# Attention row maxima carried to the score operand by an identity matmul and a ScalarE copy in place of a transfer, with the engines' step lists ordered anew

## Chip, cores and metric

One Trainium2 chip, eight cores, one launch. Each core works on 4 of 32 images and no core talks to another. The metric is the device time of the slowest core, in microseconds (us).

## The reference, cut to what matters

Five layers run over x of shape (32, 32, 32, 64): a windowed attention with a feed-forward part, a gated pair layer, a self-attention over the 1024 tokens of an image, a mixture of 32 experts that choose tokens, then the attention below, and a router over 8 experts at the end. The change is in the last attention; the steps of all layers stand in new places.

```python
def _L3_attn_ref(x, Wq, bq, Wk, bk, Wv, bv):
    TEMP = (2 * 64) ** 0.5
    q = jnp.einsum('bnf,of->bno', x, Wq) + bq
    k = jnp.einsum('bnf,of->bno', x, Wk) + bk
    v = jnp.einsum('bnf,of->bno', x, Wv) + bv
    scores = jnp.einsum('bnf,bmf->bnm', q, k) / TEMP
    alpha = jax.nn.softmax(scores, axis=-1)
    return jnp.einsum('bnm,bmf->bnf', alpha, v)

x = layer0(x); x = layer1(x)
t = to_tokens(x)
t = t + L2_attn(_ln_t(t))
t = t + L2_ffn(_ln_t(t), ...)
t = t + _L3_attn_ref(_ln_t(t), ...)
t = t + L3_ffn(_ln_t(t), ...)
```

## The kernel before, in words

A core holds its 4 images in SBUF. The program has six stages (`setup`, `blocks`, `attend`, `pool`, `qkv`, `route`), each a function that returns named steps for each engine. In what order an engine runs the steps is written out by hand in the table `ORDER`, one list per engine: "tensor" is TensorE (PE), "vector" VectorE (DVE), "scalar" ScalarE (ACT), "gpsimd" GpSimd (POOL), "sync" the queue SP. A line "qkv: score 1 4" is step `score` of stage `qkv` for image 1, tile 4. `walk` emits the steps in that order, and each step begins with waits on semaphores. So an engine never passes a step whose wait isn't met: whatever stands behind it in its list waits too.

Stage `qkv` (`stage_attend_qkv`, L1517) treats an image's 1024 tokens as 8 tiles of 128 queries. f32 values are carried as two f16 parts, a high and a low one. For tile g of image n the steps are, with the engine that runs them:

- `range` (PE, `rank` L1754): two matmuls of high parts give 128 x 1024 rough scores in one pair of PSUM banks, of which there is only one pair, so `rank` waits until the maximum before it is taken (L1759). `range` (DVE, `take_max` L1625) takes their negated row maxima, 128 x 1 in f16, into `nmax`.
- `row` (SP, L1581): a transfer of 256 bytes turns that column of 128 values into 128 values of row C of the operand `qm` (L1586). The low part of the queries is copied into rows 0 to C-1 of `qm` by the step `copy` (L1576). `kl` has a row of ones at the same place.
- `score` (PE, L1766): 16 matmuls of 128 x 128 give the scores less the row maximum. They go into one of two PSUM slots, `ps_s[:, g % 2]`, turned: keys on partitions. The step waits for `max_rowed` of its tile and for the exponentials of tile g - 2, which used the same slot (L1776).
- `score` (ACT, L1667) is the exponential into `pr`; `cut` (ACT, L1675) makes its high part `prh`; `cut` (POOL, L1694) its low part `prl`. Their ring has 4 places.
- `weigh` (PE, L1786): 23 matmul steps with the values; `final` (DVE, L1632) divides and adds to the tokens after every second tile.

Ahead of the tiles an image goes through `norm` (DVE, ACT and POOL in turn) and five `proj` steps: PE projects, ACT takes the high part, DVE the low part, and each piece waits for the one before, as images 1 to 3 share one bank. The second batch of the expert layer (`pool: ... 1`, `spread 2`, `spread 3`) is threaded through images 0 and 1 of this stage, and the norms of `route` through images 1 to 3. At the end stand `route: turn` (router logits of images 0 and 1 on PE), `gate` (18 small DVE steps) and `mix` (ACT and DVE).

`constants` (POOL, L1700) sets the constant rows of `qm`, `kl`, `vh` and `vl`. In stage `setup`, `scale` (DVE) waits for four transfers, `bias` for seven others, `join` for one. In `blocks`, `norm 0 0` (DVE) needs the first image only.

Of the kernel before, what the change touches and what calls it, by code (L numbers as in the profile page):

```python
# [1810 lines left out]
def stage_route(net, d):  # L1811
# [217 lines left out]
    def tensor(pe):  # L2029
# [40 lines left out]
        blocks: shift 1 0, shift 1 1, score 1 2, score 1 3, turn 1 0, turn 1 1, shift 1 2, shift 1 3, norm 3 4, weigh 1 0  # L2070
        blocks: weigh 1 1, turn 1 2, turn 1 3
        setup: feed 4, feed 5
        blocks: weigh 1 2, weigh 1 3, wide 0 3, norm 3 7, score 2 0, wide 0 4, merge 1 0, wide 0 5, wide 0 6, wide 0 7
        blocks: score 2 1, merge 1 1, shift 2 0, shift 2 1, wide 0 8, turn 2 0, score 2 2, score 2 3, turn 2 1, gate 0 0
        blocks: gate 0 1, weigh 2 0, weigh 2 1, gate 0 2, shift 2 2, shift 2 3, gate 0 3, score 3 0, score 3 1, turn 2 2
        blocks: turn 2 3, gate 0 4, shift 3 0, weigh 2 2, weigh 2 3, wide 1 3, shift 3 1, wide 1 4, score 3 2, gate 0 7
        blocks: shift 3 2, gate 0 8, wide 1 5, wide 1 6, wide 1 7, score 3 3, shift 3 3, merge 2 0, wide 1 8, merge 2 1
        blocks: turn 3 0, gate 1 0, turn 3 1, gate 1 1, weigh 3 0, weigh 3 1, turn 3 2, turn 3 3, gate 1 2, gate 1 3
        blocks: weigh 3 2, weigh 3 3, wide 2 3, gate 1 4, wide 2 4, wide 2 5, gate 1 7, merge 3 0, gate 1 8, wide 2 6
# [544 lines left out]
```

## Time and profile before

| | us |
|---|---|
| median of 3 runs | 432.67 (429.6 to 446.49) |
| the profiled execution's own time | 433.39 |
| its span, first to last instruction, slowest core (core 7) | 431.6 |
| spans of the eight cores | 422.2 to 431.6 |
| busy in that span: PE / DVE / ACT / POOL | 309.4 / 325.3 / 283.6 / 242.2 |
| stage `qkv`, from its first maximum to the end of its last `cut` | 284.0 to 389.2 |

The rows further down are from that one execution, on core 7. Times in them are us from the first instruction. "Idle before" is time in which the engine had nothing running ahead of that instruction, with what ended it.

### The profile page before, as it was taken

To read this page: it belongs to the slowest core of one execution; us is meant where nothing else is said; L and a number is where in the kernel's file an instruction comes from. 1 tells how busy PE (TensorE), PEld (TensorE's weight loads), DVE (VectorE), ACT (ScalarE), POOL (GpSimd) and SP (SyncE) were. 2 spreads that over 40 slices of the span, in tenths; PEclk is the share of its full clock that TensorE was granted. 3 is DMA by queue.
4 is the path that set the end of the run, shared out by engine and by line. 5 is a ranking of instruction groups with operands and counts; after the bars stand their busy time and mean duration, and the time that the engine had idled before them with its cause. 6 is when DMAs were issued, how large, how long until landed. Compare 5 with 4: busy or idle time off the path is not lost.

```text
span 431.6 us, 10382 instructions; the slowest of 8 cores (422.2 to 431.6 us)
## 1 busy us (share of the span) xinstructions
PE 309.4 (72%) x4296; PEld 216.9 (50%) x4296; DVE 325.3 (75%) x569; ACT 283.6 (66%) x479; POOL 242.2 (56%) x188
## 2 busy tenths in 40 slices
PE   0448687778577658788869793668889699996661
PEld 0324454365265534455657383336777577883210
DVE  2698765745654777798979998789779788778893
ACT  1444658934845538869975762357685869896994
POOL 8555323123275774656188113313547997996796
PEclk9999879768987768999998996589999999999997
DMA  7622432310000110110101010000100000000011
GB/s 177 162 55 54 111 88 67 82 50 2 0 2 3 50 24 2 26 50 2 26 2 27 2 27 12 2 12 13 29 15 3 14 2 14 3 2 2 2 50 49
DMA packets 13257, 14.17 MB, mean 33 GB/s; under 512 B 7124, under 2 KB 8473, under 8 KB 13210
## 3 DMA queue, kind: packets, MB, share of 16 engines
q1 hardware_dynamic: 10616, 8.10, 8.0%
q10 hardware_dynamic: 2594, 5.41, 4.9%
q8 instruction: 34, 0.56, 0.5%
q14 instruction: 13, 0.11, 0.1%
HBM read 7.33 MB, written 1.05 MB: 19 GB/s over the span
## 4 chain that ended last, share of the span: by engine, by line
PE 34%; DVE 26%; ACT 19%; issue 7%; POOL 7%; DMA 5%; ACTq 0%; POOLq 0%; DVEq 0%
ACT f_mixed_s L1995 5%; DVE a_nmax L1630 4%; DVE a_exl L1030 4%; PE banks L138 2%; DVE work_xT L149 2%; PE banks L807 2%; POOL work_rstd L103 2%; PE banks L1762 2%; DVE work_xc L84 2%; POOL work_hl L124 2%; PE banks L1780 2%; ACT a_ex L1063 2%; DMA a_qm<-a_nmax 2%; PE banks L1782 2%; PE banks L826 2%
## 5 line engine op out<-in xcount | busy, mean ns | idle before, releaser
L103 POOL TENSOR_TENSOR work_rstd<-work_ss,nhalf 128x8 f32<-128x8 f32 x28 | 50.0, 1786 | 75.2 <-DVE work_ss L97 74.9
L1698 POOL TENSOR_TENSOR a_prl<-a_pr,a_prh 128x896 f16<-128x896 f32 x32 | 61.2, 1922 | 31.0 <-ACT a_prh L1678 30.9
L1630 DVE TENSOR_REDUCE a_nmax<-banks 128x1 f16<-128x1024 f32 x32 | 39.2, 1224 | 9.5 <-PE banks L1762 8.7
L1673 ACT ACTIVATE a_pr<-banks 128x1024 f32<-128x1024 f32 x32 | 32.3, 1020 | 8.8 <-PE banks L1782 8.8
L124 POOL TENSOR_TENSOR work_hl<-work_xn,work_hl 128x504 f16<-128x504 f32 (+1 forms) x18 | 21.7, 1206 | 28.4 <-ACT work_hl L116 28.4
L1030 DVE TENSOR_TENSOR a_exl<-a_ex,a_exh 128x1024 f16<-128x1024 f32 x28 | 36.4, 1327 | 1.5 <-ACT a_exh L1070 1.2
L1780 PE MATMUL banks<-a_qx,a_kh 128*128 128x128 f16 x256 | 32.8, 224 | 2.1 <-DMA a_qm<-a_nmax 2.1
L1782 PE MATMUL banks<-a_qm,a_kl 128*128 128x128 f16 x256 | 32.7, 223 | 0.0
L1063 ACT ACTIVATE a_ex<-banks,shift 128x1024 f32<-128x1024 f32 x28 | 30.4, 1106 | 3.3 <-PE banks L1120 2.3
L1678 ACT ACTIVATE a_prh<-a_pr 128x896 f16<-128x896 f32 x32 | 30.0, 948 | 0.5
L138 PE MATMUL banks<-half_consts,work_hl 128*128 128x128 f16 x224 | 19.5, 239 | 14.7 <-POOL work_hl L124 11.7
L1119 PE MATMUL banks<-work_xT 128*128 128x512 f16 x64 | 25.1, 393 | 6.0 <-ACT a_ex L1063 5.3
L1780 PEld LDWEIGHTS banks<-a_qx,a_kh 128*128 128x128 f16 x256 | 25.4, 100 | 5.2 <-DMA a_qm<-a_nmax 3.7
L1995 ACT ACTIVATE f_mixed_s<-banks,f_gates 128x64 f32<-128x64 f32 x128 | 26.9, 499 | 0.9 <-PE banks L362 0.9
L138 PEld LDWEIGHTS banks<-half_consts,work_hl 128*128 128x128 f16 x224 | 15.4, 107 | 21.8 <-issue 11.0
L1782 PEld LDWEIGHTS banks<-a_qm,a_kl 128*128 128x128 f16 x256 | 25.6, 100 | 1.5 <-issue 0.3
L91 ACT ACTIVATE work_sq<-work_xc 128x512 f32<-128x512 f32 x28 | 17.5, 625 | 12.6 <-DVE work_xc L84 12.6
L149 DVE COPY work_xT<-banks 128x1024 f16<-128x1024 f16 x24 | 16.5, 688 | 12.0 <-PE banks L138 11.7
L1120 PE MATMUL banks<-work_xT,a_xTb 128*128 128x512 f16 x64 | 25.1, 392 | 0.0
L110 POOL TENSOR_TENSOR work_xn<-work_xc,work_rstd 128x512 f32<-128x512 f32 x22 | 24.0, 1090 | 1.4
L1800 PE MATMUL banks<-a_vl,a_prh 128*128 128x65 f16 x224 | 24.0, 192 | 0.0
L1799 PE MATMUL banks<-a_vh,a_prh 128*128 128x65 f16 x224 | 24.0, 195 | 0.0
(266 smaller groups left out, 1166.9 us busy)
## 6 DMA issues: line engine op xcount, KB each, us to landing
staged<-in_experts_dram ACTq DMA_DIRECT2D x8, 256.0 KB, 4.2
staged<-in_experts_dram ACTq DMA_DIRECT2D x4, 512.0 KB, 3.5
bl_km<-qk_high SPq DMA_DIRECT2D x32, 32.0 KB, 2.4
a_xTb<-work_xT SPq DMA_DIRECT2D x8, 128.0 KB, 2.3
out_dram<-tokens SPq DMA_DIRECT2D x4, 256.0 KB, 2.2
bl_qg<-qk_high SPq DMA_DIRECT2D x12, 64.0 KB, 2.0
tokens<-in_x_dram SPq DMA_DIRECT2D x2, 256.0 KB, 6.3
tokens<-in_x_dram ACTq DMA_DIRECT2D x2, 256.0 KB, 9.0
```

The source lines that it names most:

```text
L103: nc.gpsimd.tensor_tensor(w["rstd"], w["ss"], nhalf, ALU.pow).then_inc(ln["rstd"], 1)
L124: engine.tensor_tensor(w["hl"][:, :, low:low + n], x[:, :, 0:n], w["hl"][:, :, high:high + n], ALU.subtract).then_inc(ln["pair"], 1)
L138: last = nc.tensor.transpose(bank[:, g * P:(g + 1) * P], w["hl"][:, g, 0:2 * C], ident16)
L1030: nc.vector.tensor_tensor(exl[:, k], exps(at), exh[:, k], ALU.subtract).then_inc(low, 1)
L1063: nc.scalar.activation(exps(at), ps_s[:, m % 2], ACT.Exp, bias=shift[:]).then_inc(exped, 1)
L1630: nc.vector.tensor_reduce(nmax[:, g:g + 1], ps_a, AX.X, ALU.max, negate=True).then_inc(maxed, 1)
L1673: nc.scalar.activation(pr[:, g % RING], ps_s[:, g % 2], ACT.Exp).then_inc(exped, 1)
L1678: nc.scalar.activation(prh[:, g % RING], pr[:, g % RING, 0:P * SPLIT], ACT.Copy).then_inc(high, 1)
L1698: nc.gpsimd.tensor_tensor(prl[:, r], pr[:, r, 0:P * SPLIT], prh[:, r], ALU.subtract).then_inc(low, 1)
L1780: nc.tensor.matmul(out, kh[h][:, keys], qx[h][:, queries], start=True, stop=False, skip_group_check=True)
L1782: last = nc.tensor.matmul(out, kl[h][:, keys], qm[h][:, queries], start=False, stop=True, skip_group_check=True)
L1995: ins = nc.scalar.activation(mixed_s[:, h, e, g // 2], ps_e[:, g % BANKS, C * e:C * e + C], ACT.Identity, scale=gates[q][h][:, g, e:e + 1])
```

## The change

The column of maxima is written into column C of a 128 x 65 tile of zeros. A matmul of it with an identity puts the 128 maxima on partition C of a PSUM tile, and ACT copies that row into `qm`. The PSUM tile lies in the slot that the tile's scores will use. PE and ACT so have a new step `row` for each of 32 tiles, SP has none any more, and the lists of all engines are ordered anew.

```diff
-    nmax = sb("a3_nmax", [P, NT], F16)
     sb = Room(nc, net.rooms["qkv_set"])
...
+    nmax = Room(nc, net.rooms["qkv_top"])("a3_nmax", [P, NT, C + 1], F16)
...
-    def row_count(n, g, lag=0):
-
-        return 16 * ((NT // RING) * n + (g - lag) // RING + 1)
+    def turned_max(g):
+        return ps_s[0:C + 1, g % 2, 0:P]
     def past(n, g, lag):
         return NT * n + g >= lag
...
             sp.wait_ge(proj_high, piece_count(n, PROJ, k))
             sp.dma_start(qm[h][0:C, half_of(k)], qx[h][0:C, half_of(k)]).then_inc(copied[h], 16)
-        def row(n, g):
-            h = n % 2
-            if not past(n, g, 1):
-                sp.wait_ge(set_up, 4)
-            sp.wait_ge(maxed, count(n, g))
-            sp.dma_start(qm[h][C:C + 1, P * g:P * g + P], nmax[:, g:g + 1]).then_inc(max_rowed[g % RING], 16)
-
-        return {"copy": copy, "row": row}
+        return {"copy": copy}
     def vector(dve):
         def proj_low_part(n, k):
...
                 take_turned(nc, ln, n1, w, turn_bank(n))
         def take_max(n, g):
-            h = n % 2
             dve.wait_ge(ranged, count(n, g))
             if past(n, g, NT):
-                dve.wait_ge(max_rowed[g % RING], row_count(n, g, NT))
-            nc.vector.tensor_reduce(nmax[:, g:g + 1], ps_a, AX.X, ALU.max, negate=True).then_inc(maxed, 1)
+                dve.wait_ge(max_turned, count(n, g, NT))
+            else:
+                dve.wait_ge(set_up, 4)
+            nc.vector.tensor_reduce(nmax[:, g, C:C + 1], ps_a, AX.X, ALU.max, negate=True).then_inc(maxed, 1)
         def final(n, p):
             h = n % 2
...
             act.wait_ge(exped, count(n, g))
             nc.scalar.activation(prh[:, g % RING], pr[:, g % RING, 0:P * SPLIT], ACT.Copy).then_inc(high, 1)
-        return {"norm": norm, "proj": proj_high_part, "score": score, "cut": cut}
+        def row(n, g):
+            act.wait_ge(max_turned, count(n, g))
+            if not past(n, g, 1):
+                act.wait_ge(set_up, 4)
+            nc.scalar.activation(qm[n % 2][C:C + 1, P * g:P * g + P], turned_max(g)[C:C + 1],
+                                 ACT.Copy).then_inc(max_rowed, 1)
+
+        return {"norm": norm, "proj": proj_high_part, "score": score, "cut": cut, "row": row}
     def gpsimd(pool):
         def norm(n, step):
...
         def constants():
             pool.wait_ge(net.t_ready["t"], B)
+            nc.gpsimd.memset(nmax[:], 0.0)
             for h in range(2):
                 nc.gpsimd.memset(vh[h][:, :, C:C + 1], 1.0)
                 ins = nc.gpsimd.memset(vf[h][:, :, C:C + 1], 1.0)
...
                                         stop=True)
             last.then_inc(ranged, 1)
+        def turn_max(n, g):
+            pe.wait_ge(maxed, count(n, g))
+            if g == 0:
+                pe.wait_ge(proj_low, PROJ)
+            if past(n, g, 2):
+                pe.wait_ge(exped, count(n, g, 2))
+            nc.tensor.matmul(turned_max(g), nmax[:, g], net.ident16, start=True, stop=True,
+                             skip_group_check=True).then_inc(max_turned, 1)
+
         def score(n, g):
             h = n % 2
-            pe.wait_ge(max_rowed[g % RING], row_count(n, g))
+            pe.wait_ge(max_rowed, count(n, g))
             if not past(n, g, 1):
                 pe.wait_ge(set_up, 4)
             if g == 0:
...
-    max_rowed = [sem(f"a3_max_rowed{r}") for r in range(RING)]
+    max_turned, max_rowed = sem("a3_max_turned"), sem("a3_max_rowed")
...
     "tensor": """
...
         pool: hidden 1
-        qkv: score 0 7, range 1 1, weigh 0 4, weigh 0 5
+        qkv: weigh 0 4, range 1 1, score 0 6, score 0 7, weigh 0 5
         pool: expert 1
-        qkv: score 1 0
-        pool: diagonal 1
-        qkv: range 1 2, score 1 1
-        pool: spread 2, spread 3
-        qkv: range 1 3, weigh 0 6, weigh 0 7, range 1 4, score 1 2, range 1 5, weigh 1 0, range 1 6, score 1 3, norm 2 5
-        qkv: score 1 4, proj 2 0, weigh 1 1, score 1 5, range 1 7, score 1 6, proj 2 1, proj 2 2, weigh 1 2, weigh 1 3
-        qkv: score 1 7, proj 2 3, weigh 1 4, weigh 1 5, range 2 0, range 2 1, proj 2 4, weigh 1 6, range 2 2, weigh 1 7
-        qkv: range 2 3, score 2 0, norm 3 5, range 2 4, score 2 1, score 2 2, proj 3 0, range 2 5, score 2 3, weigh 2 0
-        qkv: proj 3 1, range 2 6, score 2 4, proj 3 2, weigh 2 1, score 2 5, proj 3 3, range 2 7, weigh 2 2, weigh 2 3
-        qkv: range 3 0, proj 3 4, score 2 6, range 3 1, score 2 7, range 3 2, weigh 2 4, weigh 2 5, range 3 3, score 3 0
-        qkv: score 3 1, range 3 4, weigh 2 6, weigh 2 7, range 3 5, score 3 2, score 3 3, range 3 6
+        qkv: row 1 0, range 1 2, score 1 0
+        pool: diagonal 1, spread 2
+        qkv: range 1 3, weigh 0 6, row 1 1
+        pool: spread 3
+        qkv: weigh 0 7, score 1 1, row 1 2, row 1 3, range 1 4, score 1 2, score 1 3, range 1 5, weigh 1 0, norm 2 5
+        qkv: row 1 4, row 1 5, range 1 6, proj 2 0, score 1 4, weigh 1 1, range 1 7, proj 2 1, score 1 5, row 1 6
+        qkv: weigh 1 2, weigh 1 3, row 1 7, proj 2 2, score 1 6, score 1 7, proj 2 3, weigh 1 4, weigh 1 5, range 2 0
+        qkv: proj 2 4, weigh 1 6, range 2 1, row 2 0, score 2 0, range 2 2, weigh 1 7, row 2 1, row 2 2, range 2 3
+        qkv: score 2 1, score 2 2, range 2 4, row 2 3, weigh 2 0, norm 3 5, score 2 3, row 2 4, range 2 5, proj 3 0
+        qkv: weigh 2 1, range 2 6, proj 3 1, row 2 5, score 2 4, range 2 7, proj 3 2, score 2 5, proj 3 3, row 2 6
+        qkv: weigh 2 2, range 3 0, proj 3 4, score 2 6, range 3 1, weigh 2 3, row 2 7, row 3 0, range 3 2, score 2 7
+        qkv: score 3 0, range 3 3, row 3 1, weigh 2 4, weigh 2 5, score 3 1, range 3 4, weigh 2 6, row 3 2, row 3 3
+        qkv: weigh 2 7, score 3 2, score 3 3, range 3 5, row 3 4
         route: turn 0 0
-        qkv: score 3 4, weigh 3 0, weigh 3 1, score 3 5, range 3 7
+        qkv: weigh 3 0, weigh 3 1, row 3 5, range 3 6, score 3 4, score 3 5, range 3 7
         route: turn 1 0
-        qkv: score 3 6
+        qkv: weigh 3 2, row 3 6, row 3 7
         route: turn 0 1
-        qkv: weigh 3 2, weigh 3 3
+        qkv: score 3 6, score 3 7
         route: turn 1 1
-        qkv: score 3 7, weigh 3 4, weigh 3 5, weigh 3 6, weigh 3 7
+        qkv: weigh 3 3, weigh 3 4, weigh 3 5, weigh 3 6, weigh 3 7
...
     "vector": """
-        setup: start, scale
+        setup: start
         blocks: norm 0 0, norm 0 1
-        setup: join
+        setup: scale, bias, join
...
     "scalar": """
...
-        qkv: score 0 7, score 1 0, cut 0 7, score 1 1, cut 1 0, cut 1 1, norm 2 1, norm 2 4, score 1 2, score 1 3
-        qkv: score 1 4, cut 1 2, proj 2 0, score 1 5, cut 1 3, proj 2 1, cut 1 4, norm 3 1, proj 2 2, cut 1 5, score 1 6
-        qkv: cut 1 6, proj 2 3, score 1 7, cut 1 7
...
+        qkv: row 0 7, score 0 6, cut 0 6, row 1 0, score 0 7, row 1 1, score 1 0, cut 0 7, cut 1 0, norm 2 1, row 1 2
+        qkv: score 1 1, cut 1 1, norm 2 4, row 1 3, score 1 2, row 1 4, score 1 3, cut 1 2, cut 1 3, proj 2 0, row 1 5
+        qkv: score 1 4, cut 1 4, proj 2 1, row 1 6, score 1 5, cut 1 5, norm 3 1, proj 2 2, row 1 7, score 1 6, cut 1 6
+        qkv: proj 2 3, row 2 0, score 1 7, cut 1 7
         route: norm 0 0
-        qkv: proj 2 4, norm 3 4, score 2 0, cut 2 0, score 2 1, cut 2 1, proj 3 0, score 2 2, score 2 3, proj 3 1
-        qkv: cut 2 2
+        qkv: proj 2 4, row 2 1, score 2 0, cut 2 0, norm 3 4, row 2 2, score 2 1, cut 2 1, row 2 3, score 2 2, row 2 4
+        qkv: score 2 3, proj 3 0, cut 2 2
         route: norm 1 0
-        qkv: proj 3 2, cut 2 3
+        qkv: proj 3 1, cut 2 3, proj 3 2, row 2 5, score 2 4, proj 3 3, cut 2 4
         route: norm 0 2
-        qkv: proj 3 3, score 2 4, cut 2 4, score 2 5, cut 2 5, score 2 6
+        qkv: row 2 6, score 2 5, cut 2 5, row 2 7, score 2 6, cut 2 6
         route: norm 1 2
-        qkv: cut 2 6, score 2 7, cut 2 7, proj 3 4, score 3 0, cut 3 0, score 3 1, cut 3 1, score 3 2, score 3 3, cut 3 2
-        qkv: cut 3 3
-        route: turn 0 0
-        qkv: score 3 4, score 3 5, cut 3 4, cut 3 5
+        qkv: row 3 0, score 2 7, cut 2 7, row 3 1, score 3 0, row 3 2, score 3 1, cut 3 0, cut 3 1, proj 3 4, row 3 3
+        qkv: score 3 2, row 3 4, score 3 3, cut 3 2, cut 3 3
+        route: turn 0 0, norm 2 0
+        qkv: row 3 5, score 3 4, row 3 6, score 3 5, cut 3 4, cut 3 5
         route: turn 1 0
-        qkv: score 3 6, cut 3 6, score 3 7, cut 3 7
+        qkv: row 3 7, score 3 6, cut 3 6, score 3 7, cut 3 7
...
     "gpsimd": """
...
+        qkv: constants
         attend: far 3 3, far 3 6
         pool: norm_sumsq 0, norm_apply 0, norm_cut 0
         attend: near 3 2
-        pool: norm_sumsq 1, norm_apply 1, norm_cut 1
-        qkv: constants
-        pool: norm_sumsq 2, norm_apply 2, norm_cut 2, norm_sumsq 3
+        pool: norm_sumsq 1, norm_apply 1, norm_cut 1, norm_sumsq 2, norm_apply 2, norm_cut 2, norm_sumsq 3
...
     "sync": """
...
         pool: mask_cut 0
-        qkv: copy 0 0, copy 0 1, row 0 0, row 0 1, row 0 2, row 0 3, row 0 4
+        qkv: copy 0 0, copy 0 1, copy 1 0, copy 1 1
         pool: mask_cut 1
-        qkv: row 0 5, row 0 6, row 0 7, row 1 0, copy 1 0, copy 1 1, row 1 1, row 1 2, row 1 3, row 1 4, row 1 5, row 1 6
-        qkv: row 1 7, copy 2 0, copy 2 1, row 2 0, row 2 1, row 2 2, row 2 3, row 2 4, copy 3 0, row 2 5, row 2 6
-        qkv: copy 3 1, row 2 7, row 3 0, row 3 1, row 3 2, row 3 3, row 3 4, row 3 5, row 3 6, row 3 7
+        qkv: copy 2 0, copy 2 1, copy 3 0, copy 3 1
         route: start
```

`nmax` gets a room of its own behind the operands. In the list of DVE, `bias` stood behind `weights 0` before. The lists of DVE and POOL, and those of all engines for the stages ahead of `qkv`, change otherwise by steps that trade places with others near them; the lists of PE and ACT for the first tiles of `qkv` take in their `row` steps in the same way as shown for the later ones.

## Rows read from the trace of the kernel before

**Rows 1.** Windows: stretch, length, busy PE, PEld, DVE, ACT, POOL; granted clock, DMA

```profile
180.00:265.00 85.00, 67.44 (x1121) 49.30 (x1117) 77.78 (x111) 61.23 (x72) 43.03 (x37) 0.96 0.07 18
...
284.00:389.20 105.20, 91.45 (x1604) 76.15 (x1604) 83.84 (x151) 81.22 (x101) 74.06 (x43) 0.98 0.06 10
...
350.40:389.20 38.80, 36.86 (x666) 31.54 (x663) 30.02 (x57) 35.80 (x43) 35.34 (x21) 1.00 0.05 6
```

**Rows 2.** Costliest groups, part 5 of the page: the steps of a tile

```profile
L1698 POOL TENSOR_TENSOR a_prl<-a_pr,a_prh 128x896 f16<-128x896 f32 x32 | 61.2, 1922 | 31.0 <-ACT a_prh L1678 30.9
...
L1630 DVE TENSOR_REDUCE a_nmax<-banks 128x1 f16<-128x1024 f32 x32 | 39.2, 1224 | 9.5 <-PE banks L1762 8.7
...
L1673 ACT ACTIVATE a_pr<-banks 128x1024 f32<-128x1024 f32 x32 | 32.3, 1020 | 8.8 <-PE banks L1782 8.8
...
L1678 ACT ACTIVATE a_prh<-a_pr 128x896 f16<-128x896 f32 x32 | 30.0, 948 | 0.5
```

**Rows 3.** Waits between 284 and 395: us in total, times, longest

```profile
PEld banks L1780 <- DMA a_qm<-a_nmax: 3.7, 4, 1.4
```

**Rows 4.** Tile nmax: the transfer of a row, from issue to landing

```profile
DMA to landing us min/median/max: 2.7/2.8/4.2
```

**Rows 5.** Chain that ended last: start, length, what

```profile
304.76 4.21 DMA a_qm<-a_nmax
...
382.52 3.55 DMA a_qm<-a_nmax
...
395.13 5.58 ACT f_mixed_s L1995 x28
```

**Rows 6.** Timeline of ACT, its smallest operations: start, length

```profile
13.58 0.31 ACT L262 ACTIVATE wa<-banks 64x192 f16<-64x192 f32 x1
...
389.13 0.20 ACT L1983 ACTIVATE f_e<-f_dl 128x16 f32<-128x16 f32 x1
```

**Rows 7.** Timeline of PE around the second expert batch

```profile
317.96 0.22 PE L1780 MATMUL banks<-a_qx,a_kh 128*128 128x128 f16 x1
...
318.94 0.55 PE L1486 MATMUL banks<-idents,f_outs 128*96 128x64 f32 x4
...
322.52 0.39 PE L1497 MATMUL banks<-f_rows_part,mask_parts 96*128 96x64 f16 x8 [0.91 <-DVE tokens L1348]
...
324.87 0.19 PE L1801 MATMUL banks<-a_vh,a_prl 128*128 128x65 f16 x1
...
325.01 0.60 PE L1762 MATMUL banks<-a_kh,a_qx 128*128 128x512 f16 x2
```

**Rows 8.** Timeline of ACT, images 1 and 2

```profile
328.43 0.63 ACT L116 ACTIVATE work_hl<-work_xn 128x504 f16<-128x504 f32 x1 [3.79 <-POOL work_xn L110]
...
341.63 0.58 ACT L1655 ACTIVATE a_kh<-banks 128x512 f16<-128x512 f32 x1
...
352.32 1.02 ACT L1673 ACTIVATE a_pr<-banks 128x1024 f32<-128x1024 f32 x1
```

**Rows 9.** Timeline of DVE, images 0 to 2

```profile
319.53 0.29 DVE L1340 TENSOR_TENSOR f_rows_out<-banks,w2b 96x128 f32<-96x128 f32 x1 [0.64 <-PE banks L1486]
...
320.42 1.23 DVE L1630 TENSOR_REDUCE a_nmax<-banks 128x1 f16<-128x1024 f32 x1
...
342.25 0.68 DVE L1600 SCALAR_TENSOR_TENSOR a_kl<-banks,a_kh 64x512 f16<-64x512 f32 x1 [1.35 <-ACT a_kh L1655]
```

**Rows 10.** Timelines of DVE and POOL near the start

```profile
9.92 0.29 DVE L294 TENSOR_SCALAR su_wc<-su_wc 65x64 f32<-65x64 f32 x1 [7.45 <-DMA su_twice<-const_twice_dram]
...
13.61 1.66 POOL L103 TENSOR_TENSOR work_rstd<-work_ss,nhalf 128x8 f32<-128x8 f32 x1 [3.44 <-DVE work_ss L97]
...
27.42 1.23 DVE L510 SCALAR_TENSOR_TENSOR qk_low<-banks,qk_high 128x1024 f16<-128x1024 f32 x1
```

**Rows 11.** Timeline of POOL in `pool`, where the constants come

```profile
216.13 2.03 POOL L103 TENSOR_TENSOR work_rstd<-work_ss,nhalf 128x8 f32<-128x8 f32 x1 [8.98 <-DVE work_ss L97]
```

More of the change, by code:

```diff
@@ L1803, in weigh @@
             last.then_inc(weighed, 1)
-        return {"norm": norm, "proj": project, "range": rank, "score": score,
+        return {"norm": norm, "proj": project, "range": rank, "row": turn_max, "score": score,
                 "weigh": weigh}
@@ L2070 @@
[L2070 to L2079, printed above, removed]
-        blocks: wide 2 7
+        blocks: norm 2 7, merge 0 0
@@ L2107 @@
+        pool: norm_turn 1, logits 0 0, logits 0 1
+        attend: weigh 3 0, weigh 3 1, score 3 2, score 3 3, score 3 4, score 3 5, score 3 6, weigh 3 2
+        pool: turn 0
+        attend: score 3 7, weigh 3 3
+        pool: gather 0
+        attend: weigh 3 4, weigh 3 5, weigh 3 6, weigh 3 7
         pool: hidden 0, expert 0, diagonal 0, spread 0, spread 1, norm_turn 2, norm_turn 3, logits 1 0, logits 1 1
         qkv: norm 0 5, proj 0 0, proj 0 1, proj 0 2, proj 0 3, norm 1 5, range 0 0, proj 1 0, proj 0 4, range 0 1
-        qkv: range 0 2, proj 1 1, score 0 0, score 0 1, range 0 3, score 0 2, proj 1 2, proj 1 3, range 0 4, weigh 0 0
+        qkv: range 0 2, row 0 0, row 0 1, proj 1 1, score 0 0, score 0 1, range 0 3, proj 1 2, row 0 2, row 0 3
@@ L2197 @@
         blocks: gate 3 8
-        attend: far 2 2, low 0 5, low 0 6
+        attend: far 2 2, high 0 5, low 0 5, low 0 6
         blocks: last 3 0
@@ L2227 @@
         pool: max 1
-        qkv: proj 0 0, proj 0 1, proj 0 2, proj 0 3, norm 1 5, range 0 0, range 0 1, proj 1 0, proj 0 4, range 0 2
-        pool: prob 1, top 1, rest 1
-        qkv: proj 1 1, range 0 3, proj 1 2
-        pool: mask 1
-        qkv: proj 1 3, range 0 4
-        pool: turn 1, mask_cut 1, gather 1
-        qkv: range 0 5, final 0 0, range 0 6, range 0 7, final 0 1, proj 1 4, range 1 0
+        qkv: proj 0 0, proj 0 1, proj 0 2, proj 0 3, norm 1 5, range 0 0
+        pool: prob 1
@@ L2235 @@
+        qkv: range 0 1, proj 1 0, proj 0 4, range 0 2
+        pool: top 1, rest 1
+        qkv: proj 1 1
+        pool: mask 1
+        qkv: range 0 3, proj 1 2, range 0 4, proj 1 3
+        pool: turn 1
+        qkv: range 0 5, final 0 0
+        pool: gather 1
+        qkv: range 0 6, range 0 7, proj 1 4, final 0 1, range 1 0
         pool: hidden 1
-        qkv: range 1 1, final 0 2
-        pool: expert 1, diagonal 1
+        qkv: range 1 1
+        pool: mask_cut 1, expert 1
         qkv: range 1 2
+        pool: diagonal 1
@@ L2275 @@
-        pool: load 3, load 4
-        blocks: norm 1 7, shift 0 2, shift 0 3
+        setup: take 2
+        blocks: norm 1 2
+        pool: load 2
+        blocks: norm 0 7
+        pool: weights 2
+        blocks: norm 1 4
+        pool: load 3
+        blocks: norm 2 2
+        pool: load 4
+        blocks: shift 0 0, shift 0 1
         pool: weights 3, weights 4
-        blocks: turn 0 2, turn 0 3, norm 2 4, windows 0 1
+        blocks: turn 0 0, turn 0 1, shift 0 2, norm 3 0, norm 1 7, shift 0 3, turn 0 2
@@ L2292 @@
+        pool: weights 5, weights 6
+        blocks: shift 1 0, shift 1 1, wide 0 0, turn 1 0, turn 1 1
+        pool: load 7
+        blocks: shift 1 2, shift 1 3, turn 1 2, wide 0 2, norm 3 4
+        setup: take 4
+        blocks: wide 0 3, turn 1 3
+        setup: take 5
+        pool: load 8
+        blocks: norm 3 7, windows 1 1, wide 0 4, wide 0 5, wide 0 6, wide 0 7
         pool: weights 7
-        blocks: wide 0 4, wide 0 5, wide 0 6, wide 0 7
+        blocks: shift 2 0, shift 2 1, wide 0 9
```

287 lines of the change are left out of this document (143 added, 144 removed).

## Prediction, made before the changed kernel ran

> **What bounds the kernel now.** I read the windows first, then the costliest groups, the waits of stage `qkv`, the tile of the maxima, the chain of waits, and last the timelines of PE, ACT, DVE and POOL. The windows [rows 1] show that no engine rules the whole stage: in the 105.2 us from 284.0 to 389.2 PE is busy 91.5, DVE 83.8, ACT 81.2 and POOL 74.1. In the last 38.8 us of it, from 350.4, three are nearly full at once: PE 36.9, ACT 35.8, POOL 35.3. What ACT is given there, it pays for; ahead of it ACT has 24.0 - 3.0 = 21 us to spare.
>
> One tile goes round the engines: range on PE, maximum on DVE (1.22 us), row, score on PE, exponential (1.02) and cut (0.95) on ACT, low part on POOL (1.92), weigh on PE [rows 2]. The scores take PE about 0.9 us (the first matmul at 317.96, the next step at 318.94), a range 0.6, a weigh about 0.8 [rows 7].
>
> The transfer of a row lands 2.7 to 4.2 us after its issue [rows 4], but hardly anyone waits for it: PE did so 4 times, 3.7 us in all [rows 3], since each row is issued well ahead of its score. The chain that ended last has two of the 32 transfers, 4.21 and 3.55 us, and behind them the mixes of `route`, which begin at 395.13 [rows 5].
>
> **Part 1, the transfer goes.** After the maximum come a matmul of 65 x 128, the copy on ACT and two semaphores. The matmul is of the size of one of the score's (16 in 0.9 us, so 0.06 us of PE, 0.22 to its end [rows 7]), 32 of them 1.9 us in a stage where PE idles 13.7. The trace has no copy of 1 x 128 on ACT. Its neighbours are 0.20 us (128 x 16) and 0.31 (64 x 192 from PSUM) [rows 6]; I take 0.25, so 32 x 0.25 = 8.0 us of ACT, between 6.4 and 9.9. From maximum to score it makes about 0.8 us, 2 to 3 less than the transfer, where nothing else is waited for.
>
> These rows already say that the copies cost more where ACT is full. "VectorE: DVE Perf Modes" of the Trainium skill, in its section on the TRN2 errata, gives a ScalarE operation from PSUM a fixed 172 cycles beside its elements, at 1.2 GHz. That speaks against moving a row of 128 numbers to ACT: an estimate by it is (172 + 128) / 1200 = 0.25 us, 8.0 us in all, nearly all of it fixed; no operation of this shape is in the trace. The sum would be the same by it.
>
> **Part 2, the row becomes a step that three engines wait at.** This is the part that costs. PE's `row g` waits for its maximum and for the exponential of g - 2; ACT's `row g` waits for PE; PE's `score g` waits for ACT. The transfer stood in SP's queue, where nothing was held up behind it. Now a row that isn't ready holds up all that its engine has listed behind it.
>
> Up to PE's expert step of the second batch, at 316.3, I followed the new lists with the durations of [rows 2, 7] and came out even, to 0.3 us. From there:
>
> (a) ACT's list reads row 1 0, score 0 7, row 1 1, score 1 0, cut 0 7. PE has row 1 1 only behind score 1 0, diagonal 1, spread 2, range 1 3 and weigh 0 6. With score 1 0 done at about 319.25 there follow diagonal 0.45, DVE's product and two small steps behind it 0.85 (from 319.53 to the maximum at 320.42 [rows 9]) until spread 2 may run, spread 0.4, range 0.45, weigh 0.8: row 1 1 at 322.3, its copy done at 322.8. ACT ended exponential 0 7 at 319.3 and stands 3.3 us, with the exponential of 1 0 ready behind the row. Then exponential 1 0 to 323.85, cut 0 7 to 324.7, POOL to 326.65, weigh 0 7 to 327.5, score 1 1 to 328.4. Before, weigh 0 7 and score 1 1 were both done with the last matmul at 324.87 [rows 7]. That is +3.5.
>
> (b) From there to the end of ACT's proj 2 3: 18.6 us by the new lists, against 342.21 - 324.87 = 17.3 [rows 7, 8]. PE has rows 1 2 and 1 3, and 1 4 and 1 5, side by side. The second waits for an exponential that ACT runs only after its copy of the first: turn 0.2, copy 0.25, exponential 1.05, some 1.5 us of idle PE for each pair. What they cost is partly paid by a gap that goes: ACT stood 3.79 us for POOL's norm [rows 8], and the norm's wait now lies beside the others. +1.3.
>
> (c) Call the end of proj 2 3 p. DVE's low part is done at p + 0.75 (0.68 [rows 9]), range 2 0 at p + 1.4, its maximum at p + 2.7, range 2 1 at p + 3.15, and only then comes PE's row 2 0; its copy is done at p + 3.75. ACT stands 3.5 us, with exponential 1 7, ready for long, behind it. Then exponential 1 7 p + 4.8, cut 5.7, POOL 7.6, weigh 1 7 8.4, row 2 1 with its copy 9.0, exponential 2 0 10.05, score 2 1 11.5 and its exponential done at p + 12.75. Before it was 352.32 + 1.02 - 342.21 = 11.13 [rows 8]. +1.6. Together 3.5 + 1.3 + 1.6 = +6.4 at the exponential of 2 1.
>
> (d) From there to the last cut: 35.9 us before, ACT idle 3.0 of the 38.8 in that window [rows 1]. Added: 13 rows at 0.25 make 3.2, the square of `route: norm 2 0` listed earlier 0.6, and five waits of ACT at rows that PE has behind other steps: 2 4 (behind score 2 3, 0.8), 2 7 (behind weigh 2 3, 0.8), 3 2 (behind weigh 2 6, which waits for POOL, 2.4), 3 4 (0.6) and 3 6 (behind score 3 5 and weigh 3 2, 2.0), 6.6 in all. Of the old idle 1.9 goes with them. 3.2 + 0.6 + 6.6 - 1.9 = +8.5.
>
> So the last cut moves by 6.4 + 8.5 = +14.9, from 389.2 to 404.1. The low part, the gates and the mixes start from it, and the 36.4 us from 395.13 to the end have the same steps: +14.9 at the end.
>
> **Part 3, constants and queues.** Setting `nmax` to zero is one more operation of POOL; POOL stands 8.98 us ahead of 216.13 for DVE [rows 11], close behind the new place, which hides it. Were that cover gone, it would cost a microsecond at most, less than one low part (1.92). SP's early copies of image 1 delay only `mask_cut 1`'s transfers behind projections that are done by then: nothing. The maximum's new wait, for the turn of eight tiles before, is met long ahead.
>
> **Part 4, the other stages anew.** DVE runs norm 0 0 ahead of `scale`, whose transfers it stood 7.45 us for at 9.92; POOL's first power, at 13.61, had stood 3.44 for DVE [rows 10]. It can start some 2.5 us earlier and the low part of the first queries, at 27.42, with it. Against that, `bias`, which waits for seven transfers, now stands ahead of `join`. I take -2.5, between 0 and -4. For the rest of `blocks` and `attend` I take 0: in 180 to 265 DVE is busy 77.8 of 85.0 [rows 1] and neighbours trading places take nothing off it. Its bounds are -4 and +4.
>
> **The sum.** The profiled execution took 433.39, 0.72 above the median of 432.67. 433.4 - 2.5 + 14.9 = 445.8; less the 0.7, 445 on the median's scale. With the bounds (copies 0.20 to 0.31, start 0 to -4, the rest 4 either way) its own range is 438 to 453.
>
> **The rivals.**
> 1. Faster: the transfers are what holds the stage. For it: the chain has two, 4.21 and 3.55 [rows 5]; with 0.8 for each it would be 7.8 - 1.6 = 6.2 shorter, and with the start at its best, -4: 433.4 - 10.2 = 423.2. It decides if the new lists put every turn early enough that ACT never stands at a row. Against it: PE waited 3.7 us in all [rows 3], and the lists at (a) and (c).
>
> By "SBUF — State Buffer" of the Trainium skill, on the setup-cost knee, each transfer costs some 2 us whatever its size, mostly for completion; the landing times [rows 4] agree and lie above it. Taken by itself, 32 x 2 = 64 us an estimate would have gone; the waits that the trace shows allow a tenth of it.
>
> 2. No change: the waits at the rows don't come, or fall into idle time. ACT has 24.0 us of it from 284 to 389.2 [rows 1]. Were PE at each turn half a microsecond to one earlier than in my walk, and ACT that much later, only the 3.2 of copies in the full stretch and two of the paired rows at 0.75 would be left: 433.4 - 2.5 + 3.2 + 1.5 = 435.6. For it: a walk of 100 steps by mean durations errs. Against: in (a) and (c) the order is fixed by the lists, not by tenths.
>
> 3. The change not doing what it says, rows still by transfer, can't be: SP has no such step left.
>
> **Chances.** Two per cent, 8.65 us, is about what a measurement of this kernel can tell from no change: 424.0 and 441.3 are the limits. The forecast gets 0.50, of it 0.05 below 441.3; rival 2 gets 0.32, of it 0.02 above; rival 1 gets 0.18, of it 0.03 above 424.0. Faster 0.15, same 0.05 + 0.30 + 0.03 = 0.38, slower 0.47. The range of 427 to 453 leaves out most of rival 1 and a little above the forecast's own end.
>
> **What would show it.** The queue's transfers of `nmax` are gone, and ACT has 32 new operations of about 0.25 us. If I am right, ACT stands over 3 us ahead of the copies of rows 1 1 and 2 0, PE about 1.5 between paired turns, the last cut ends near 401.6 (404.1 less the start's 2.5), and the distance from there to the end is as before. If ACT's idle time ahead of the copies sums to under 3 us, rival 2 or 1 holds. If norm 0 0's power on POOL doesn't start before 13.6, the start's gain is wrong. A copy of over 0.31 us would make part 1 too small.

## The result, and the profile after

| | ratio to the kernel before (95%) | median, us |
|---|---|---|
| changed kernel | 1.0475 (1.0427 to 1.0523) | 453.2 |
| kernel before, beside it | | 431.39 |

The medians are over all executions; the ratios leave out those in which one die ran longer at a lower clock. The change costs 4.75%, some 20.5 us. The timeline of core 7, the slowest in both profiles, shows that this is the sum of two larger numbers of opposite sign. Four points of it:

| core 7, us | before | after | shift |
|---|---|---|---|
| first maximum of `qkv` | 284.0 | 272.8 | -11.2 |
| end of the last `cut` | 389.2 | 405.5 | +16.3 |
| first mix of `route` | 395.1 | 414.7 | +19.6 |
| end of the span | 431.6 | 451.2 | +19.6 |

So the early stages gained 11.2 us, stage `qkv` lost 27.5 from its first maximum to its last cut, and the stretch behind it, to the first mix, another 3.3. The other cores agree on the stage: from first maximum to last cut the eight take 103.6 to 107.4 us before and 132.2 to 133.4 after. Here is the tile of the maxima in the kernel after (L1623 is L1630 of before), to be held against [rows 4]. The transfers are gone; 32 matmuls and the memset of POOL have come.

```profile
L1623 DVE TENSOR_REDUCE a_nmax<-banks x32: 1206/1226/1228, 272.8 to 393.8; 128x1 f16<-128x1024 f32 x32
...
L1773 PE MATMUL banks<-half_consts,a_nmax x32: 216/219/314, 277.4 to 396.6; 128*65 128x128 f16 x32
L1703 POOL MEMSET a_nmax<- x1: 963/963/963, 196.1 to 196.1; 128x520 f16 x1
```

Next, the waits between 272 and 400, as in [rows 3] (total, times, longest). L1677 is ACT's copy, L1666 its exponential, L1773 PE's turn, L1790 the score, L1805 the weigh.

```profile
ACT a_qm L1677 <- PE banks L1773: 26.8, 14, 4.3
...
PE banks L1773 <- ACT a_pr L1666: 10.5, 7, 1.5
PEld banks L1790 <- ACT a_qm L1677: 8.1, 9, 1.7
...
PE banks L1805 <- POOL a_prl L1698: 4.2, 2, 4.0
```

Where PE had waited 3.7 us for transfers, ACT now stands 26.8 us ahead of its copies, and PE 10.5 ahead of its turns, seven times exactly 1.5. The four largest waits of ACT are those of rows 1 1, 1 2, 2 0 and 2 1, in its timeline (start, length, idle before):

```profile
313.58 0.27 ACT L1677 ACTIVATE a_qm<-banks 1x128 f16<-1x128 f32 x1 [3.26 <-PE banks L1773]
...
321.45 0.27 ACT L1677 ACTIVATE a_qm<-banks 1x128 f16<-1x128 f32 x1 [4.35 <-PE banks L1773]
...
345.31 0.27 ACT L1677 ACTIVATE a_qm<-banks 1x128 f16<-1x128 f32 x1 [3.40 <-PE banks L1773]
...
352.70 0.27 ACT L1677 ACTIVATE a_qm<-banks 1x128 f16<-1x128 f32 x1 [4.13 <-PE banks L1773]
```

In the windows of the same kernel (columns as in [rows 1]) the granted clock, third from the right, falls in three stretches (in the second it is 0.51 from 350 to 357; ahead of them, from 279 to 285, it is 0.50 too), where the kernel before has 0.98 over the stage.

```profile
316.00:326.00 10.00, 6.75 (x64) 5.98 (x65) 4.29 (x7) 4.33 (x8) 7.84 (x6) 0.50 0.01 2
...
345.00:357.00 12.00, 6.79 (x67) 5.26 (x65) 6.03 (x10) 6.22 (x10) 6.45 (x5) 0.72 0.01 2
...
400.00:416.00 16.00, 13.68 (x152) 11.03 (x150) 9.73 (x30) 6.00 (x14) 8.64 (x6) 0.50 0.00 1
```

0.50 is 1.2 GHz of 2.4. What PE did ahead of the first fall stands in its timeline, the first lines below: it idled 3.97 us for POOL's low part, and then the f32 matmuls of weigh took 0.69 us the pair, the score's 0.31 each (0.22 in [rows 7]) and the range 1.06 (0.60).

```profile
317.75 0.69 PE L1805 MATMUL banks<-a_vf,a_pr 128*128 128x65 f32 x2 [3.97 <-POOL a_prl L1698]
319.40 0.30 PE L1790 MATMUL banks<-a_qx,a_kh 128*128 128x128 f16 x1
...
322.91 0.28 PE L1773 MATMUL banks<-half_consts,a_nmax 128*65 128x128 f16 x1 [1.50 <-ACT a_pr L1666]
322.99 1.06 PE L1763 MATMUL banks<-a_kh,a_qx 128*128 128x512 f16 x2
```

### The profile page after: what moved, and what is told of

The parts are those of the page before. It is cut to its first block, busy times and chain, and to the rows that moved or that the text cites. A ratio compares the mean times of both kernels' runs of the same rounds, so it can differ in the third digit from the quotient of the medians.

```text
span 451.2 us, 10486 instructions; the slowest of 8 cores (441.6 to 451.2 us)
## 1 busy us (share of the span) xinstructions
PE 323.4 (72%) x4328; PEld 226.3 (50%) x4328; DVE 326.5 (72%) x569; ACT 295.0 (65%) x511; POOL 243.9 (54%) x189
## 4 chain that ended last, share of the span: by engine, by line
PE 38%; ACT 22%; DVE 20%; POOL 9%; issue 6%; DMA 2%; ACTq 1%; POOLq 0%; DVEq 0%
ACT f_mixed_s L2005 5%; DVE a_exl L1030 4%; PE banks L1790 3%; PE banks L1792 3%; PE banks L1763 3%; POOL work_rstd L103 3%; ACT a_pr L1666 3%; POOL work_hl L124 2%; PE banks L138 2%; DVE work_xc L84 2%; DMA su_fc<-in_fc_dram 2%; DVE work_xT L149 2%; PE banks L1805 2%; PE banks L807 2%; ACT work_hl L116 2%
## 5 line engine op out<-in xcount | busy, mean ns | idle before, releaser
L1698 POOL TENSOR_TENSOR a_prl<-a_pr,a_prh 128x896 f16<-128x896 f32 x32 | 60.2, 1892 | 58.0 <-ACT a_prh L1671 58.0
L1623 DVE TENSOR_REDUCE a_nmax<-banks 128x1 f16<-128x1024 f32 x32 | 39.2, 1224 | 20.1 <-PE banks L1763 19.6
L1790 PE MATMUL banks<-a_qx,a_kh 128*128 128x128 f16 x256 | 36.9, 238 | 5.2 <-ACT a_qm L1677 5.1
L1666 ACT ACTIVATE a_pr<-banks 128x1024 f32<-128x1024 f32 x32 | 32.8, 1024 | 7.5 <-PE banks L1792 4.5
L1792 PE MATMUL banks<-a_qm,a_kl 128*128 128x128 f16 x256 | 36.8, 238 | 0.0
L1790 PEld LDWEIGHTS banks<-a_qx,a_kh 128*128 128x128 f16 x256 | 27.3, 108 | 9.9 <-ACT a_qm L1677 8.1
L1792 PEld LDWEIGHTS banks<-a_qm,a_kl 128*128 128x128 f16 x256 | 27.7, 108 | 1.5 <-issue 0.6
L1809 PE MATMUL banks<-a_vh,a_prh 128*128 128x65 f16 x224 | 27.5, 206 | 0.0
L1810 PE MATMUL banks<-a_vl,a_prh 128*128 128x65 f16 x224 | 27.4, 204 | 0.0
L1811 PE MATMUL banks<-a_vh,a_prl 128*128 128x65 f16 x224 | 27.3, 204 | 0.0
L1677 ACT ACTIVATE a_qm<-banks 1x128 f16<-1x128 f32 x32 | 8.5, 268 | 27.2 <-PE banks L1773 26.8
L138 PEld LDWEIGHTS banks<-half_consts,work_hl 128*128 128x128 f16 x224 | 16.3, 111 | 19.5 <-issue 13.1
L97 DVE TENSOR_REDUCE work_ss<-work_sq 128x8 f32<-128x520 f32 x28 | 19.2, 687 | 9.3 <-ACT work_sq L91 9.2
```

Source lines behind the costliest of these rows:

```text
L138: last = nc.tensor.transpose(bank[:, g * P:(g + 1) * P], w["hl"][:, g, 0:2 * C], ident16)
L1623: nc.vector.tensor_reduce(nmax[:, g, C:C + 1], ps_a, AX.X, ALU.max, negate=True).then_inc(maxed, 1)
L1666: nc.scalar.activation(pr[:, g % RING], ps_s[:, g % 2], ACT.Exp).then_inc(exped, 1)
L1698: nc.gpsimd.tensor_tensor(prl[:, r], pr[:, r, 0:P * SPLIT], prh[:, r], ALU.subtract).then_inc(low, 1)
L1790: nc.tensor.matmul(out, kh[h][:, keys], qx[h][:, queries], start=True, stop=False, skip_group_check=True)
L1792: last = nc.tensor.matmul(out, kl[h][:, keys], qm[h][:, queries], start=False, stop=True, skip_group_check=True)
```

## The experiments

All ratios are to the kernel before, run beside them on the same chip. The table puts the kernels that take the change apart in a line.

| | early lists | lists of `qkv` | rows | ratio (95%) |
|---|---|---|---|---|
| `old_end` | new | old | transfer | 0.9786 (0.9731 to 0.9842) |
| `work_only` | new | old | transfer, and the row work with no wait | 0.9803 (0.9755 to 0.9851) |
| `new_lists_transfer3` | new | new | transfer | 0.9814 (0.9774 to 0.9854) |
| `rows_fitted` | new | old, rows put where ready | PE and ACT | 0.9931 (0.9886 to 0.9976) |
| `act_rows_later` | new | new, nine rows of ACT later | PE and ACT | 1.0208 (1.0132 to 1.0284) |
| `warm` | new | new, PE filled in two gaps | PE and ACT | 1.0373 (1.0323 to 1.0423) |
| changed kernel | new | new | PE and ACT | 1.0475 (1.0427 to 1.0523) |
| `old_lists_rows` | new | old, rows by a rule | PE and ACT | 1.0531 (1.0480 to 1.0582) |
| `old_start` | old | new | PE and ACT | 1.0672 (1.0617 to 1.0728) |

**The two halves.** `old_end` runs the code of before; each list is the changed one up to the end of `pool` and the old one from there. `old_start` is the reverse, on the changed code. On PE, `old_end` reads:

```diff
         pool: hidden 0, expert 0, diagonal 0, spread 0, spread 1, norm_turn 2, norm_turn 3, logits 1 0, logits 1 1
         qkv: norm 0 5, proj 0 0, proj 0 1, proj 0 2, proj 0 3, norm 1 5, range 0 0, proj 1 0, proj 0 4, range 0 1
-        qkv: range 0 2, row 0 0, row 0 1, proj 1 1, score 0 0, score 0 1, range 0 3, proj 1 2, row 0 2, row 0 3
+        qkv: range 0 2, proj 1 1, score 0 0, score 0 1, range 0 3, score 0 2, proj 1 2, proj 1 3, range 0 4, weigh 0 0
...
```

> New lists up to stage pool, the lists of the kernel before from the first step of qkv on, rows by transfer as before. Theory A (the two halves of the change add up): the 11.7 us that the changed kernel's stages ahead of qkv gain stay to the end, so 431.4 - 11.7 = 419.7 us, between 417 and 423, with the last cut near 377.5 (389.2 - 11.7). Rival B (the early stages only hand their gain to waits of qkv, which is held by something else, such as the expert batch): 428 to 432.

> Lists of the kernel before up to stage pool, the changed lists and the row steps from qkv on. Theory A (adding up): the changed kernel without its gain of 11.7, 453.2 + 11.7 = 465 us, between 461 and 469. Rival B (the loss in qkv comes of the new start, since the lists were ordered for it): 450 or less.

Measured: 423.16 and 462.0 us. Theory A held in both, at the upper end of its range in the first (the kernel before took 433.76 beside these, so 0.9786 is 422 on its 431.4): 0.9786 x 1.0672 = 1.0444, against 1.0475 for the whole. The halves add up, so the new early lists are worth 2.1% (about 9 us) and the new end costs 6.7% (about 29). `old_end` beats both kernels.

**The new order without the row steps.** Three kernels, which differ in SP's list alone: SP is a queue too, and its rows had to be put back among its other steps. The third reads:

```diff
-        qkv: copy 0 0, copy 0 1, copy 1 0, copy 1 1
-        pool: mask_cut 1
+        qkv: copy 0 0, copy 0 1, row 0 0, row 0 1, row 0 2, row 0 3, row 0 4, row 0 5, row 0 6, row 0 7, copy 1 0
+        qkv: copy 1 1, row 1 0
+        pool: mask_cut 1
+        qkv: row 1 1, row 1 2, row 1 3, row 1 4, row 1 5, row 1 6, row 1 7, copy 2 0, copy 2 1, row 2 0
...
```

> All lists of the changed kernel, but no row steps on PE and ACT; SP transfers the rows as in the kernel before. Theory A (the loss in qkv is engines standing at row steps: ACT 26.8 us ahead of its copies, PE 10.5 at turns): both waits are gone and nearly all of the loss with them, 420 to 428 us. Rival B (it is the order of the other steps, such as the paired scores and the late weighs, and the row steps are innocent): 440 to 453.

> As new_lists_transfer, but SP copies the low parts of image 1 behind row 0 7 and not ahead of row 0 0. There the first transfer was issued at 278.8 us against 273.6 with the old end, and PE waited 20.1 us for rows. Theory A (row steps are nearly the whole loss; that run was spoilt by SP's order): 421 to 429 us. Rival B (the new order of the other steps costs about 18 us by itself, as 441.3 against 423.2 says): 437 to 444.

> As new_lists_transfer2, with SP's mask transfer behind row 1 0 and not ahead of row 0 7; there PE stood 6.02 us ahead of score 0 7 for a row that SP issued late. Theory A (with SP's queue out of the way the new order of the other steps still costs something by itself, since scores stand close behind their maxima): 429 to 435 us. Rival B (the order is innocent, all was SP): 421 to 427. Rival C (SP's queue was not on the path): 436 to 441.

Measured: 441.33, 438.66 and 426.41 us; the ratios of the first two are 1.0173 (1.0083 to 1.0264) and 1.0100 (1.0058 to 1.0142). These two read like rival B and misled me: most of their lost time was SP standing at a copy or at the mask with rows behind it, as the third, which moves nothing else, says. In the second, PE's weight loads waited 16.3 us for rows, 6.2 for one of them:

```profile
PEld banks L1780 <- DMA a_qm<-a_nmax: 16.3, 8, 6.2
```

The third gives 0.9814, below the range of its theory A and inside rival B's: its interval overlaps `old_end`'s, so the new order of the other steps costs at most about 1%. It isn't quite free: the stage, from first maximum to last cut, takes 109.5 to 112.1 us on the eight cores, in `old_end` 104.3 to 107.6. From there to the changed kernel, 453.2 - 426.4 = 26.8 us, the only difference is how the rows travel.

**The work without the waits.**

```diff
+            nc.tensor.matmul(ps_s[0:C + 1, g % 2, 0:P], net.ident16[:, 0:C + 1], net.ident16, start=True, stop=True,
+                             skip_group_check=True)
...
+            nc.scalar.activation(spare[C:C + 1, g % 4], ps_s[C:C + 1, g % 2, 0:P], ACT.Copy)
             nc.scalar.activation(pr[:, g % RING], ps_s[:, g % 2], ACT.Exp).then_inc(exped, 1)
```

> The kernel old_end (423.2 us, rows by transfer) with the work of the row steps added and none of their waits: 32 matmuls of 65 x 128 ahead of the scores into the same slot, and 32 copies of 1 x 128 on ACT ahead of the exponentials, whose result nothing reads. Theory A (the work itself is cheap, the waits are what costs): 32 x 0.27 = 8.6 us of ACT, of which the 14 rows in the full stretch lie on the path, 425 to 430 us. Rival B (the work is the loss): 438 to 450.

Measured: 426.31 us, theory A. Against `old_end` it is 3 us by the medians, and the intervals overlap; the stage takes 109.4 to 110.8 us on the eight cores, some 4 to 5 more. The 8.6 us of copies are not the loss; the waits are.

**Where the rows stand.** Three placings of the same 32 steps. `act_rows_later` moves nine of ACT's (the first edit below is one); `old_lists_rows` and `rows_fitted` put all of them into the old lists (the second edit shows ACT's in `rows_fitted`).

```diff
-        qkv: row 0 7, score 0 6, cut 0 6, row 1 0, score 0 7, row 1 1, score 1 0, cut 0 7, cut 1 0, norm 2 1, row 1 2
+        qkv: row 0 7, score 0 6, cut 0 6, row 1 0, score 0 7, score 1 0, row 1 1, cut 0 7, cut 1 0, norm 2 1
...
-        qkv: score 0 7, score 1 0, cut 0 7, score 1 1, cut 1 0, cut 1 1, norm 2 1, norm 2 4, score 1 2, score 1 3
+        qkv: row 1 0, score 0 7, score 1 0, row 1 1, cut 0 7, score 1 1, cut 1 0, row 1 2, cut 1 1, norm 2 1, norm 2 4
```

> The changed kernel with nine of ACT's 32 row steps (0 2, 0 4, 1 1, 1 2, 1 4, 2 0, 2 1, 3 2, 3 6) moved one place back, behind the exponential of the tile before, which is ready when ACT stands at the row. Theory A (ACT standing at a row with a ready exponential behind it is the larger part of the loss): ACT's idle time ahead of the copies falls from 26.8 to under 12 us and the time by 8 to 16, to 437 to 445 us. Rival B (PE is the bound, its paired rows and its waits for low parts): ACT's idle time only moves to other steps, 450 to 455.

> Changed code with the new lists up to pool and the old lists from qkv on, into which the 32 row steps are put by a rule: ACT takes row g right behind the exponential of g - 1, PE turns it one step ahead of its score. Theory A (a row step costs only its copy and a short wait where no engine stands at it): 423.2 plus 32 x 0.27 = 8.6 on ACT, about half of it where ACT is full, and some waits of PE for copies: 427 to 433 us. Rival B (the round of three engines for each row costs of itself, wherever it stands in the lists): 438 or more. Rival C (row by PE and ACT is as good as by transfer): 421 to 425.

> The old lists from qkv on with the row steps of the change, each put where the trace of old_end says that its maximum, its slot and its copy are ready: PE's turn ahead of the first step that starts after these, ACT's copy ahead of the first exponential or cut that starts after the turn. Theory A (it is where the rows stand in the lists that costs, not the way by PE and ACT): work_only and a few us, 426 to 434. Rival B (a row by PE and ACT costs 10 us and more in any list, as each late step holds up the next engine): 436 to 446. Rival C (worse than the rule of old_lists_rows): 450 or more.

Measured: 441.89, 455.68 and 430.24 us. Moving nine steps of ACT by one place gave back 11 us, and its idle time ahead of the copies fell from 26.8 to 13.1, theory A, though it had asked for under 12. Part of it only moved, as rival B said: ACT's waits for scores ahead of exponentials rose from 4.5 to 10.7. The largest wait of the changed kernel is one of these; with exponential 1 1 put ahead of row 1 2, ACT stands as long at the exponential:

```profile
319.62 1.02 ACT L1666 ACTIVATE a_pr<-banks 128x1024 f32<-128x1024 f32 x1 [4.24 <-PE banks L1792]
```

The rule of `old_lists_rows` was worse than the change, in the range of rival B (438 or more): ACT hardly stands at rows (9.2 us) but PE now does, at the scores, 29 times for its weight loads and 23 for its matmuls:

```profile
PEld banks L1790 <- ACT a_qm L1677: 30.7, 29, 1.9
...
PE banks L1790 <- ACT a_qm L1677: 21.1, 23, 1.8
```

Fitted to a trace, the same steps cost 430.24 - 426.31 = 4 us more than their work alone and 1.5 points over transfers (0.9931 for 0.9786). That is theory A, and against rival B's "wherever it stands". This kernel is 0.7% faster than the one before, which it owes to the new early lists. What is left of the waits in `rows_fitted`, with ACT's at its copies 0.2 us:

```profile
PEld banks L1790 <- ACT a_qm L1677: 10.3, 13, 1.4
...
PE banks L1790 <- ACT a_qm L1677: 5.6, 9, 0.9
```

So nearly all of the loss is made by the places of the row steps in the lists, whichever engine pays; the order of the other steps, which differs too between `rows_fitted` and the changed kernel, was worth at most about 1% above. No placing tried here was better than the transfer.

**The clock.** Matmuls of identity by identity, whose result nothing reads, go into the score slot that is free at the time.

```diff
+        def warm(n, g, times):
+            pe.wait_ge(exped, count(n, g))
+            for _ in range(times):
+                nc.tensor.matmul(ps_s[:, g % 2, 0:P], net.ident16, net.ident16, start=True, stop=True,
+                                 skip_group_check=True)
...
-        qkv: weigh 0 7, score 1 1, row 1 2, row 1 3, range 1 4, score 1 2, score 1 3, range 1 5, weigh 1 0, norm 2 5
+        qkv: warm 1 0 50, weigh 0 7, score 1 1, row 1 2, row 1 3, range 1 4, score 1 2, score 1 3, range 1 5, weigh 1 0
```

> The changed kernel, with 50 matmuls of identity by identity put ahead of weigh 0 7 and 52 ahead of range 2 2, into the free score slot, where PE idles 3.97 and 3.35 us and its granted clock then falls to 0.5 (316 to 325 and 350 to 357); nothing reads what they write. Theory A (part of the loss is the clock: weigh, score and range at half speed on the path behind these two gaps, each some 2 to 2.5 us longer): the clock of both stretches is 1.00 and the time 448 to 450. Rival B (PE is not what is late there): same clock gain, 452 to 455. Rival C (the clock falls whatever PE does in the gap): 452 to 455 with the clock at 0.5.

Measured: 448.33 us (447.5 by the ratio), theory A. In the profile of `warm`, core 7 comes to both gaps earlier than in the changed kernel, at about 308 and 337 us. Its granted clock is 1.00 in every window from 300 to 357, of which these two hold the gaps:

```profile
300.00:316.00 16.00, 12.38 (x256) 10.84 (x252) 10.18 (x22) 9.29 (x13) 8.25 (x5) 1.00 0.04 11
...
326.00:345.00 19.00, 15.59 (x274) 13.22 (x270) 13.06 (x23) 11.72 (x17) 9.90 (x7) 1.00 0.03 6
```

The same steps took less time: from the copy of row 1 1 to that of row 1 4, 12.5 us for 15.1, and from row 2 0 to row 2 3, 11.4 for 13.8, together 4.9. Work that is thrown away gave back 1.0 point of the ratio, some 4.4 us. The third stretch was not filled.

**The start.** `start_only` is the kernel before with the first steps of DVE changed; `old_end_old_start` is `old_end` with them as they were.

```diff
-        setup: start, scale
+        setup: start
         blocks: norm 0 0, norm 0 1
-        setup: join
+        setup: scale, bias, join
```

> The kernel before with one edit of the change: DVE runs norm 0 0 and norm 0 1 ahead of scale, and bias ahead of join. The forecast's theory: 2.5 us gained at the start stay to the end, ratio 0.994 (0.991 to 0.998). Rival B (the early norm waits again for weights that come from scale and join, so that nothing is left at 21 us): ratio 0.998 to 1.003. Rival C (bias ahead of join and feed 2 costs more than that): over 1.003.

> The kernel old_end (423.2 us, ratio 0.979) with DVE's first steps back in their old order: scale ahead of norm 0 0, join behind norm 0 1, bias behind weights 0. Theory A (the gain of the early stages is made by the order of blocks behind the start, as start_only alone gained nothing): ratio 0.974 to 0.983, the same. Rival B (the early start is passed on by the new lists, where the changed kernel is 3.5 us ahead from 60 us on): ratio 0.985 to 0.989.

Measured: 1.0042 (1.0007 to 1.0076) and 0.9794 (0.9739 to 0.9849). Alone, the early norm costs a little, at the edge of rivals B and C; within the new lists it changes nothing. The gain of the early stages isn't made there.

## Why the prediction came out as it did

The forecast was 445 us, slower, within 427 to 453; 453.2 was measured, 0.2 past the upper end. The direction and its mechanism were right. Two sizes were not, and they partly cancelled: what follows the first maximum cost 27.5 + 3.3 = 30.8 us where 14.9 were forecast, and the stages ahead of it gained 11.2 where 2.5 were. That the time came out at the end of the range and not some 16 us past the forecast is luck.

1. *Part 2, three engines wait at a row.* Shown right, by `new_lists_transfer3` and `work_only` on one side and `act_rows_later` and `rows_fitted` on the other. In detail: ACT at row 1 1 was to stand 3.3 us and stood 3.26; at row 2 0, 3.5 and 3.40; paired rows were to cost PE 1.5 each, and seven gaps of 1.50 stand in the trace.
2. *Its sum, +14.9, was the mis-sized term:* from the first maximum to the last cut it is 27.5. At the prediction's own milestones on core 7 each part came out larger:

| us added | forecast | measured |
|---|---|---|
| up to the second expert batch (L1331, from 318.14 to 308.93, -9.2 against -11.2) | 0 | 2.0 |
| (a) to the end of score 1 1 | 3.5 | 5.3 |
| (b) to the end of proj 2 3 | 1.3 | 3.6 |
| (c) to the end of exponential 2 1 | 1.6 | 5.0 |
| (d) to the end of the last `cut` | 8.5 | 11.6 |

   The ends of (a), (b) and (c) in the kernel after, to be held against 324.87, 341.63 and 352.32 of [rows 7, 8]:

```profile
320.99 0.31 PE L1792 MATMUL banks<-a_qm,a_kl 128*128 128x128 f16 x1
...
341.34 0.58 ACT L1648 ACTIVATE a_kh<-banks 128x512 f16<-128x512 f32 x1
...
357.04 1.03 ACT L1666 ACTIVATE a_pr<-banks 128x1024 f32<-128x1024 f32 x1 [1.24 <-PE banks L1792]
```

   The 4.35 us at row 1 2, the largest wait, are not a missing term: PE turns row 1 2 right behind score 1 1, so ACT had to wait for that score in any case (`act_rows_later`: 4.24), and the walk had it late in (a). The waits of (d), too, were near their forecast: at rows 2 4, 2 7, 3 2, 3 4 and 3 6 ACT stood 5.5 us for 6.6. Two things were missing. In (c), behind row 2 0, I followed ACT and PE but not DVE: its maximum of 2 1 waited behind a norm sum whose square ACT ran only after the row. DVE's timeline of after shows it (idle before in brackets); PE's range 2 2 waited 3.35 us for that maximum, and the copy of row 2 1 ended at 352.97, 2 us behind the walk's p + 9.0:

```profile
348.17 0.69 DVE L97 TENSOR_REDUCE work_ss<-work_sq 128x8 f32<-128x520 f32 x1 [3.61 <-ACT work_sq L91]
348.78 1.22 DVE L1623 TENSOR_REDUCE a_nmax<-banks 128x1 f16<-128x1024 f32 x1
```

   And the whole walk took durations at the full clock, while PE's long waits were followed by half the clock: weigh 0 7 and score 1 1 took 3.3 us (317.75 to 321.1) for the walk's 1.75. `warm` prices two of the three stretches at about 5 us, of the 27.5 - 14.9 = 12.6; how the rest divides was not tried. "TensorE: Matmul & The Clock Gate" of the Trainium skill says in its part on the clock gate that the throttled clock is the default and activity releases it. The trace agrees (0.50 behind an idle of 3.97 us, 1.00 with the gap filled); I had read the clock of before as given.
3. *"The mixes start from it, the same steps: +14.9 at the end".* This step failed by 3.3 us, from the last cut to the first mix. The cores of the same profile show what it goes with: from the last cut to the first mix the four with a granted clock of 1.00 in that stretch (0, 1, 5, 6) took 6.2 to 6.3 us, core 7 at 0.50 took 9.2, the other three at 0.66 to 0.85 took 8.2 to 9.3. So about 3.0 of the 3.3 go with the clock, and 0.3 is left against the 5.9 of before.
4. *Part 1.* The copy was taken as 0.25 us and measured 0.27, inside its bounds; its work costs 3 us by the medians of `work_only` and 4 to 5 by its stage, where 3.2 were forecast for the stretch in which ACT is full. "Nearly all of it fixed" doesn't follow from the figures beside it: 172 of 300 cycles are 57%.
5. *Part 4 failed.* The start was to give 2.5 us and gives nothing (`start_only`, `old_end_old_start`), though its signs came: norm 0 0's power began earlier (10.2 for 13.6), and the low part of the first queries too (25.1 for 27.4). In `start_only` on core 7 these are 13.0 and 28.0. The rest of `blocks` and `attend` was to give 0 within 4; the new lists of these stages are worth 2.1%, more than that bound. The timelines of core 7 show where: image 0's gated product (L578) begins 8.7 us earlier, and the exponentials of `attend` 13.0. I had called DVE full in 180 to 265 and let that stand for the stages ahead of it as well. Which of the steps traded makes it is left open: the lists of `blocks` alone were not run apart from `attend`'s.
6. *Rivals.* Rival 1's weak point was named rightly: `new_lists_transfer3` against the changed kernel says that transfers, issued early enough, hold PE little: 9.0 us in seven waits there, 3.7 in the kernel before. Taking them away gained nothing in any list tried. Rival 2, waits that fall into ACT's idle time, is refuted by the 26.8 us.

## What to carry to other kernels

A transfer of a few hundred bytes looks slow by its landing time, but in a queue where nothing stands behind it it costs only what somebody waits for it (here 3.7 us for 32 transfers that land after 2.7 to 4.2): read that wait first. If a step must go to busy in-order engines instead, its place in each list decides: put it where its inputs are ready by a trace, and look for every ready step that it would hold up, on the third and fourth engine too. Don't take the longest wait for the cost of a place: see first what the engine would have waited for without it. And split a change that mixes a mechanism with a new order before judging it: here one half was worth 2% and was hidden by the other.
